# A one-layer decoder on eight cores: later clears, weights rounded beside the mixer, five items of tile 0 first, three up banks, and holds of GpSimd

## The chip, the cores and the metric

One Trainium2 chip. The same program runs on 8 cores, each on one of 8 sequences. The metric is the device time of the slowest core, in microseconds (us), as the median of the runs.

## What is computed

The reference, cut to what matters, for one sequence of 256 tokens with 256 features:

```python
# mixer
xz = (layernorm(x) * ln_g + ln_b) @ W_in.T + b_in;  x_proj, z = split(xz);  z = silu(z)
B_proj = x_proj @ W_B.T * dt.mean()
x_mean = causal_conv(B_proj, mean over d of A_bar ** t)       # 16 states
x = layernorm(2 * x + ((x_mean @ W_C.T + D_skip * x_proj) * z) @ W_out.T + b_out)
# attention, 8 heads of 32, k = v = ctx
ig, fg = [x, ctx, ctx] @ igate_w.T + igate_b, [x, ctx, ctx] @ fgate_w.T + fgate_b
log_D = cumsum(logsigmoid(fg))[s] - cumsum(logsigmoid(fg))[t] + ig[t],  t <= s
C = (q @ k.T / sqrt(32)) * exp(log_D - max(log_D))
h = C @ v / (max(|sum(C)|, exp(-max(log_D))) + 1e-6);  x = layernorm(x + headnorm(h) * norm_w)
# experts: top 2 of 6 by sigmoid, and a shared one
y = sum_e ge[:, e] * ((silu(x @ ew1[e].T) * (x @ ew3[e].T)) @ ew2[e].T) + shared(x)
out = layernorm(x + y)
```

All is float32. The experts' products are made of two rounded parts of each operand (a high part in fp32r and the rest), three matmuls for one.

## The kernel before, in words

The tokens are two tiles of 128 (t = 0, 1). Nothing is planned by a program: `build` writes each engine's list by hand, each engine works its list in order, and semaphores tie them. All DMAs are on SyncE's queue.

*Front.* SyncE (line 274 on) loads the columns, x, the projection weights, the small weights, `wc`, `row`, `ctx_t`, `wout`; then it waits for the decay means, stores them (line 286), waits for that, and loads the Toeplitz blocks `toep` (line 290), `ctb`, the keys `kbd` (line 296, after GpSimd's clear of line 350), waits for `toep`, and loads the experts' weights `raw[0]` to `raw[6]` (line 303, 768 KB each, four slots). VectorE makes the log of the decays (line 625), the powers, and the statistics of x (line 594); GpSimd the reciprocal roots (line 346); TensorE projects (line 1016), sums the convolution (line 1058) and projects out (line 1083). VectorE normalises into `x1` (lines 698 and 606).

*Weights.* An expert e has three parts m (up a, up b, down). ScalarE rounds `raw` into `wh` (`expert_hi`, line 451), GpSimd takes the rest into `wl` (`expert_lo`, line 374, two instructions to a part). Both are placed by hand between other steps, in the order of e and m.

*Attention.* For each tile TensorE turns x1 (`turn_x1`, line 1102), ScalarE copies it (`copy_q`, line 470), TensorE forms the gates (`gates`, line 1109), ScalarE takes exp and ln, and VectorE runs the gate chain: `forget_least` (709), `log_forget` (716), `cumulate` (723), `gate` (729), `running_max` (735), `gate_lo` (741), `max_lo` (747), `max_log` (752). Six units (tile, key block, parity) follow: `scores` (1118) and `log_decays` (1129, 1134) on TensorE, `decay` (497) on ScalarE, `weigh` (757) on VectorE, `numerators` (1148) on TensorE; units 0 and 1 are tile 0, 2 to 5 tile 1. Then `copy_num` (763), `turn_sums` (1166), the head norm (773 to 813; its scale is a power on GpSimd, line 382, for tile 1), and the second layer norm into `acc`. `turn2` (1190), `x2_hi` (523) and `x2_lo` (823) give the two parts of x2; `logits` (1201) and `gating` (837 to 853, with a power on GpSimd, line 387) give the experts' shares.

*Experts.* ITEMS (line 62) lists 14 pairs (expert, tile), expert 0 being the shared one. Item i goes through `up(i)` (lines 1214 to 1218) into one of two banks, `silu` (529), `hidden` (866), `turn_hidden` (1226), `hidden_hi` (535), `hidden_lo` (872) and `down(i)` (1239 to 1241). Buffers of `sil`, `hbuf`, `hh` and `hl` are two deep. In the loop TensorE does `up(i)`, `down(i - 2)`, `turn_hidden(i - 1)`. Tile 1's first `up` needs its `x2_lo`; each item but those of expert 0 needs its tile's shares. The last layer norm and the stores follow.

## Time and profile before

| | us |
|---|---|
| runs | 101.8, 102.09, 100.4: median 101.8 |
| the profiled execution, its own time | 100.44 |
| its span, core 1, the slowest | 98.7 |
| spans of cores 0 to 7 | 96.5, 98.7, 95.0, 98.6, 94.5, 96.8, 95.2, 96.5 |
| TensorE busy, core 1 | 79.1 (80%) |
| VectorE, ScalarE, GpSimd busy, core 1 | 58.0, 42.1, 47.5 |

The span runs from the first to the last instruction of one core; some 1.7 us of the own time lie around it. Matmuls are pipelined and their ends are modelled. In a timeline a row is one instruction, or several alike (x8) with the time from the first to the last end. PE is TensorE, DVE VectorE, ACT ScalarE, POOL GpSimd, SPq the queue of SyncE.

### The profile page before, as it was taken

What the parts mean: (1) busy time and instruction counts of PE and PEld (TensorE: products, weight loads), DVE (VectorE), ACT (ScalarE), POOL (GpSimd) and SP (SyncE); (2) the same over time, 40 slices, a digit from 0 to 9 for tenths busy, and PEclk for the clock granted to TensorE, in tenths of its full rate; (3) what the DMA queues carried; (4) which work ended last, traced back from release to release, by engine and by line L of the source; (5) the groups of instructions that cost most, each with busy time, mean ns of one, the idle gap of its engine ahead of it and who ended that gap; (6) DMA issues with size and microseconds to landing.
All of it is one profiled execution on the core that took longest, in us unless ns stands there. A gap on an engine that the chain in (4) does not pass through costs nothing.

```text
span 98.7 us, 1608 instructions; the slowest of 8 cores (94.5 to 98.7 us)
## 1 busy us (share of the span) xinstructions
PE 79.1 (80%) x531; PEld 61.6 (62%) x531; DVE 58.0 (59%) x162; ACT 42.1 (43%) x98; POOL 47.5 (48%) x92
## 2 busy tenths in 40 slices
PE   4917999799896957999998837694979999995520
PEld 1206378578595655997767625584858888884410
DVE  3699841755769997797228577307862444444541
ACT  5138161875245564766607231233219933333100
POOL 5845600000699994059391487008935998000220
PEclk9998557999999999999999999999999999999998
DMA  0899019989991182700170000000000000000011
GB/s 17 161 297 335 32 27 310 132 252 316 276 364 42 27 291 30 284 15 0 35 284 7 0 0 0 0 0 0 0 0 0 0 7 0 3 0 0 0 53 53
DMA packets 3656, 9.01 MB, mean 91 GB/s; under 512 B 560, under 2 KB 1984, under 8 KB 3648
## 3 DMA queue, kind: packets, MB, share of 16 engines
q1 hardware_dynamic: 3648, 8.91, 30.1%
q8 instruction: 4, 0.07, 0.3%
q14 instruction: 4, 0.03, 0.1%
HBM read 8.63 MB, written 0.28 MB: 90 GB/s over the span
## 4 chain that ended last, share of the span: by engine, by line
PE 54%; DVE 25%; issue 8%; POOL 4%; DMA 2%; ACT 2%; POOLq 1%; DVEq 0%
PE ps L1214 5%; PE ps L1215 5%; PE ps L1218 5%; PE ps L1016 4%; PE ps L1148 3%; PE ps L1239 3%; PE ps L1118 3%; PE ps L1241 2%; DVE log_a L625 2%; PE ps L1240 2%; PE ps L1226 2%; DMA col<-in_cols 2%; DVE fcum L723 2%; PE ps L1201 2%; PE ps L1083 2%
## 5 line engine op out<-in xcount | busy, mean ns | idle before, releaser
L374 POOL TENSOR_TENSOR wl<-raw,wh 128x256 fp32r<-128x256 f32 x42 | 30.4, 754 | 2.6 <-ACT wh L451 2.5
L346 POOL TENSOR_TENSOR rstd<-rstd,minus_half 128x1 f32<-128x1 f32 x8 | 4.4, 553 | 33.3 <-DVE rstd L602 33.2
L1214 PE MATMUL ps<-wh,xh 128*128 128x512 f32 x28 | 12.3, 439 | 1.7 <-POOL wl L374 1.7
L1239 PE MATMUL ps<-wh,hh 128*128 128x256 f32 x28 | 8.4, 300 | 5.7 <-DVE hl L872 5.7
L451 ACT ACTIVATE wh<-raw 128x512 fp32r<-128x512 f32 x21 | 12.2, 623 | 1.8 <-DMA raw<-in_moe_w 1.8
L529 ACT ACTIVATE sil<-ps 128x256 f32<-128x256 f32 x14 | 5.3, 382 | 15.8 <-PE ps L1218 15.8
L1215 PE MATMUL ps<-wl,xh 128*128 128x512 f32 x28 | 11.1, 395 | 0.0
L866 DVE SCALAR_TENSOR_TENSOR hbuf<-sil,ge,ps 128x256 f32<-128x256 f32 x12 | 5.8, 481 | 7.9 <-ACT sil L529 7.7
L1239 PEld LDWEIGHTS ps<-wh,hh 128*128 128x128 f32 x28 | 5.3, 188 | 7.9 <-issue 6.6
L872 DVE TENSOR_TENSOR hl<-ps,hh 128x256 fp32r<-128x256 f32 x14 | 5.9, 423 | 5.7 <-ACT hh L535 5.7
L535 ACT ACTIVATE hh<-ps 128x256 fp32r<-128x256 f32 x14 | 5.4, 383 | 8.6 <-PE ps L1226 8.4
L1218 PE MATMUL ps<-wh,xl 128*128 128x512 f32 x28 | 8.8, 395 | 0.0
L1118 PE MATMUL ps<-q_t,kbd 128*128 128x128 f32 x48 | 6.6, 281 | 2.0 <-DVE g L729 2.0
L1241 PE MATMUL ps<-wl,hh 128*128 128x256 f32 x28 | 7.9, 281 | 0.0
L1240 PE MATMUL ps<-wh,hl 128*128 128x256 f32 x28 | 7.9, 281 | 0.0
L1118 PEld LDWEIGHTS ps<-q_t,kbd 128*128 128x128 f32 x48 | 5.8, 192 | 2.3 <-DVE g L729 2.3
L1214 PEld LDWEIGHTS ps<-wh,xh 128*128 128x128 f32 x28 | 5.3, 188 | 3.0 <-POOL wl L374 1.9
L978 PE MATMUL ps<-still 128*128 128x512 bf16 x15 | 6.1, 563 | 1.2 <-DVE still L609 1.2
L387 POOL TENSOR_TENSOR pe__157<-base_e,nlg 128x6 f32<-128x6 f32 x2 | 2.7, 1332 | 7.6 <-DVE nlg L839 7.6
L1218 PEld LDWEIGHTS ps<-wh,xl 128*128 128x128 f32 x28 | 5.3, 189 | 1.2
L1016 PE MATMUL ps<-xt,win 128*128 128x256 f32 x16 | 5.8, 516 | 0.0
L1215 PEld LDWEIGHTS ps<-wl,xh 128*128 128x128 f32 x28 | 5.3, 189 | 0.7
(190 smaller groups left out, 171.9 us busy)
## 6 DMA issues: line engine op xcount, KB each, us to landing
raw<-in_moe_w SPq DMA_DIRECT2D x7, 768.0 KB, 6.2
win<-in_win_t SPq DMA_DIRECT2D x1, 512.0 KB, 5.4
toep<-arev SPq DMA_DIRECT2D x2, 256.0 KB, 3.0
sw<-in_smallw SPq DMA_DIRECT2D x1, 334.0 KB, 6.6
row<-in_rows SPq DMA_DIRECT2D x1, 259.0 KB, 6.2
x_tm<-in_x SPq DMA_DIRECT2D x1, 256.0 KB, 3.0
cx_t<-in_ctx_t SPq DMA_DIRECT2D x1, 256.0 KB, 6.4
wout<-in_wout_t SPq DMA_DIRECT2D x1, 256.0 KB, 6.6
```

The lines of the kernel that those rows point to most:

```text
L374: ins = gp.tensor_tensor(wl[e][:, m, c], raw[:, e % RAW_SLOTS, m, c], wh[e][:, m, c].bitcast(F32), ALU.subtract)
L451: sc.activation(wh[e][:, m], raw[:, e % RAW_SLOTS, m], ACT.Copy).then_inc(s_wh, 1)
L872: v.tensor_tensor(hl[:, i % 2], turned(HIDDEN, i % 2), hh[:, i % 2].bitcast(F32), ALU.subtract).then_inc(s_hl, 1)
L978: te.matmul(ps[:, b, :], still[:, 0:P], still[:], start=True, stop=True)
L1016: return te.matmul(o, win[:, c, j * P:(j + 1) * P], xt[:, c, :], start=c == 0, stop=c == KC - 1)
L1118: last_ = te.matmul(ps[:, SCORES[u], i * P:(i + 1) * P], kbd[:, hg, hi_, k * P:(k + 1) * P], q_t[:, hg, t * P:(t + 1) * P], start=True, st ...
L1214: te.matmul(o, xh[:, c, tile], wh[e][:, 0:2, c, :], start=c == 0, stop=False)
L1215: te.matmul(o, xh[:, c, tile], wl[e][:, 0:2, c, :], start=False, stop=False)
L1218: last_ = te.matmul(o, xl[:, c, tile], wh[e][:, 0:2, c, :], start=False, stop=c == KC - 1)
L1239: te.matmul(o, hh[:, i % 2, f], wh[e][:, 2, f, :], start=False, stop=False)
L1240: te.matmul(o, hl[:, i % 2, f], wh[e][:, 2, f, :], start=False, stop=False)
L1241: last_ = te.matmul(o, hh[:, i % 2, f], wl[e][:, 2, f, :], start=False, stop=e == NE and f == KC - 1)
```

## The change

SyncE loads `raw[0]` ahead of the decay means' store; `wout`, `ctx_t` and `raw[1]` follow `toep`. GpSimd clears `xwin`, `gh`, `mh` and `kbd` (now in two instructions) only when VectorE's four masks are made, and adds `gw_ctx` after that. `expert_hi(0, (0,))` stands ahead of the mixer's windows, the rest of expert 0 and all of expert 1 ahead of `copy_q(0)`, the first part of expert 2 between `copy_q(0)` and `copy_q(1)`. GpSimd does the low parts of expert 0 and one part of expert 1 ahead of the first layer norm's roots, then waits for tile 0's `max_lo`, and again for tile 0's normalised x2. The low parts come in the order LOWS. ITEMS begins with five items of tile 0; `up` has three banks; `down` lags three items in the loop. The router's four small matmul pairs become four of 12 columns, and VectorE adds the halves. Units are weighed and summed ahead of the second gate chain's last steps. Each engine's list is put in another order to match.

```diff
...
 DECAYS = 4
-ITEMS = [(0, 0), (1, 0), (2, 0), (3, 0), (0, 1), (1, 1), (2, 1), (4, 0), (3, 1), (5, 0), (4, 1), (6, 0), (5, 1), (6, 1)]
+ITEMS = [(0, 0), (1, 0), (2, 0), (3, 0), (4, 0), (0, 1), (1, 1), (2, 1), (5, 0), (3, 1), (6, 0), (4, 1), (5, 1), (6, 1)]
+LOWS = [(0, 0), (0, 1), (0, 2), (1, 0), (1, 1), (1, 2), (2, 0), (2, 1), (3, 0), (3, 1), (4, 0), (4, 1), (2, 2), (3, 2),
+        (4, 2)] + [(e, m) for e in (5, 6) for m in range(3)]
+def lows(e, *parts):
+    return 1 + max(LOWS.index((e, m)) for m in parts)
...
     X2T, LG_COL = (0, 0), 2 * P
-    UP, HIDDEN, DOWN = (2, 3), (4, 7), (6, 5)
+    UP, HIDDEN, DOWN = [2, 3, 5] + [2, 3, 1] * 4, (4, 7), (6, 5)
...
             sp.dma_start(row[:], rows.partition_broadcast(P)).then_inc(s_row, 16)
-            sp.dma_start(cx_t[:], ctx_t.rearrange("(c p) n -> p c n", p=P)).then_inc(s_cxt, 16)
-            sp.dma_start(wout[:], wout_t).then_inc(s_wout, 16)
+            sp.dma_start(raw[:, 0], moe_w[0]).then_inc(s_raw[0], 16)
...
                     .then_inc(s_toep[i], 16)
+            sp.dma_start(wout[:], wout_t).then_inc(s_wout, 16)
+            sp.dma_start(cx_t[:], ctx_t.rearrange("(c p) n -> p c n", p=P)).then_inc(s_cxt, 16)
+            sp.dma_start(raw[:, 1], moe_w[1]).then_inc(s_raw[1], 16)
             sp.dma_start(ctb[:], ctx.rearrange("(t p) d -> p t d", p=P)).then_inc(s_ctb, 16)
             cxv = ctx_t.rearrange("(c h p) n -> p c h n", h=HG, p=DH)
-            sp.wait_ge(s_kz, 3)
+            sp.wait_ge(s_kz, 2 + KC)
             for h in range(HG):
...
                 sp.wait_ge(s_toep[i], 16)
-            for e in range(NE + 1):
+            for e in range(2, NE + 1):
                 if e >= RAW_SLOTS:
-                    sp.wait_ge(s_wl, 3 * (e - RAW_SLOTS + 1))
+                    sp.wait_ge(s_wl, lows(e - RAW_SLOTS, 0, 1, 2))
                 sp.dma_start(raw[:, e % RAW_SLOTS], moe_w[e]).then_inc(s_raw[e], 16)
...
             select(head_rows[:], s_hrow, 2, 1.0, ALU.not_equal, -LO, [[-1, NH]], 1)
-            gp.memset(gh[:].bitcast(F32), 0.0).then_inc(s_kz, 1)
-            gp.memset(mh[:].bitcast(F32), 0.0).then_inc(s_kz, 1)
...
-            gp.memset(xwin[:], 0.0).then_inc(s_xwz, 1)
-            gp.memset(kbd[:], 0.0).then_inc(s_kz, 1)
             pool.wait_ge(s_half, 1)
...
                 rsqrt(0, t)
-            pool.wait_ge(s_sw, 16)
-            gp.tensor_tensor(gw_ctx[:], gw[:, KC:2 * KC, :], gw[:, 2 * KC:3 * KC, :], ALU.add).then_inc(s_gwc, 1)
             gp.memset(ones[:], 1.0).then_inc(s_ones, 1)
...
             gp.memset(picked[:], -5.0).then_inc(s_pad8, 1)
+            pool.wait_ge(s_masks, 4)
+            gp.memset(xwin[:], 0.0).then_inc(s_xwz, 1)
+            gp.memset(gh[:].bitcast(F32), 0.0).then_inc(s_kz, 1)
+            gp.memset(mh[:].bitcast(F32), 0.0).then_inc(s_kz, 1)
+            for c in range(KC):
+                gp.memset(kbd[:, c], 0.0).then_inc(s_kz, 1)
+            pool.wait_ge(s_sw, 16)
+            gp.tensor_tensor(gw_ctx[:], gw[:, KC:2 * KC, :], gw[:, 2 * KC:3 * KC, :], ALU.add).then_inc(s_gwc, 1)
             def expert_lo(e, parts=(0, 1, 2)):
...
-                pool.wait_ge(s_gate[t], 2)
+                pool.wait_ge(s_gate[t], 3)
                 gp.tensor_tensor(pe_[:, t], base_e[:], nlg[:, t], ALU.pow).then_inc(s_pexp, 1)
...
-            for t in range(T):
-                rsqrt(1, t)
+            expert_lo(0)
+            expert_lo(1, (0,))
+            rsqrt(1, 0)
+            rsqrt(1, 1)
             pool.wait_ge(s_e, 2)
...
             gp.tensor_tensor(wr2[:, :, 1, :], wr, wr2[:, :, 0, :].bitcast(F32), ALU.subtract).then_inc(s_wr, 1)
-            expert_lo(0, (0,))
             pool.wait_ge(s_vm, 1)
...
-            expert_lo(0, (1, 2))
-            expert_lo(1)
+            pool.wait_ge(s_ml, 1)
+            expert_lo(1, (1, 2))
+            expert_lo(2, (0, 1))
             rsqrt(2, 0)
-            expert_lo(2)
+            pool.wait_ge(ln[2]["normed"], 1)
+            expert_lo(3, (0, 1))
             router_exp(0)
-            expert_lo(3, (0,))
+            expert_lo(4, (0,))
             head_scale(1)
-            expert_lo(3, (1,))
+            expert_lo(4, (1,))
+            expert_lo(2, (2,))
             rsqrt(2, 1)
             expert_lo(3, (2,))
+            expert_lo(4, (2,))
             router_exp(1)
-            for e in range(4, NE + 1):
+            for e in range(5, NE + 1):
                 expert_lo(e)
...
+            expert_hi(0, (0,))
             act.wait_ge(s_dtmc, 1)
...
             sc.preload_act_table_set("natural_log_exp_and_others")
-            expert_hi(0)
+            expert_hi(0, (1, 2))
+            expert_hi(1)
...
                 act.wait_ge(s_row_step[t], 4)
-                act.wait_ge(s_kz, 3)
+                act.wait_ge(s_kz, 2)
                 sc.activation(gh[0:GR, t * P:(t + 1) * P], g[:, t * P:(t + 1) * P], ACT.Copy).then_inc(s_gh, 1)
...
                     act.wait_ge(s_h, i - 1)
-                sc.activation(sil[:, i % 2, :], ps[:, UP[i % 2], 0:D], ACT.Silu).then_inc(s_sil, 1)
+                sc.activation(sil[:, i % 2, :], ps[:, UP[i], 0:D], ACT.Silu).then_inc(s_sil, 1)
...
             copy_q(0)
+            expert_hi(2, (0,))
             copy_q(1)
...
             max_hi(0)
-            expert_hi(1, (0, 1))
+            expert_hi(2, (1, 2))
             decay(0)
...
             exp_max(0)
+            copy_exp_max(0)
             gate_hi(1)
-            expert_hi(1, (2,))
+            squares(0)
             max_hi(1)
-            copy_exp_max(0)
-            squares(0)
-            expert_hi(2, (0,))
+            expert_hi(3, (0,))
             head_guess()
...
             decay(3)
-            expert_hi(2, (1,))
+            expert_hi(3, (1,))
             decay(4)
-            expert_hi(2, (2,))
+            expert_hi(3, (2,))
             x2_hi(0)
...
             copy_exp_max(1)
-            expert_hi(3, (0,))
+            expert_hi(4, (0,))
             squares(1)
+            hidden_hi(0)
             silu(1)
-            hidden_hi(0)
-            expert_hi(3, (1, 2))
+            expert_hi(4, (1,))
             silu(2)
             hidden_hi(1)
-            expert_hi(4, (0,))
             silu(3)
             hidden_hi(2)
+            silu(4)
+            hidden_hi(3)
             x2_hi(1)
-            for i in range(4, len(ITEMS)):
+            expert_hi(4, (2,))
+            hidden_hi(4)
+            for i in range(5, len(ITEMS)):
                 silu(i)
-                hidden_hi(i - 1)
-                if i == 4:
-                    expert_hi(4, (1, 2))
-                if i in (6, 7):
-                    expert_hi(i - 1)
+                if i > 5:
+                    hidden_hi(i - 1)
+                if i in (5, 6):
+                    expert_hi(i)
             hidden_hi(len(ITEMS) - 1)
...
                                                 ALU.mult, ALU.subtract))
+                    then(v.tensor_tensor(nlg[:, t], nlg[:, t], ps[:, X2T[t], LG_COL + NE:LG_COL + 2 * NE],
+                                         ALU.subtract))
                     then(v.tensor_scalar(nlg[:, t], nlg[:, t], 88.0, -88.0, ALU.min, ALU.max))
...
-                def finish():
+                def rank():
                     dve.wait_ge(s_pexp, t + 1)
...
                                                 ALU.add, ALU.add))
+                def finish():
                     then(v.match_replace(rest[:, t], picked[:, t], pr[:, t], 0.0))
...
-                return begin, finish
+                return begin, rank, finish
...
                     dve.wait_ge(s_ht, i - 1)
-                b = ps[:, UP[i % 2], D:2 * D]
+                b = ps[:, UP[i], D:2 * D]
                 if e == 0:
...
             log_forget(1)
+            weigh(0)
             cumulate(1)
+            weigh(1)
             gate(1)
-            weigh(0)
-            weigh(1)
+            gate_lo(1)
+            copy_num(0)
             running_max(1)
-            copy_num(0)
-            gate_lo(1)
-            max_lo(1)
             largest_norm(0)
...
             variance(0)
-            max_log(1)
+            max_lo(1)
             newton()
...
             add_eps(2, 0)
+            max_log(1)
+            normalise(2, 0, r2, acc)
             weigh(2)
-            normalise(2, 0, r2, acc)
             weigh(3)
...
             weigh(4)
-            begin0, finish0 = gating(0)
-            begin1, finish1 = gating(1)
+            begin0, rank0, finish0 = gating(0)
+            begin1, rank1, finish1 = gating(1)
             weigh(5)
...
             copy_num(1)
-            finish0()
-            hidden(1)
+            rank0()
             largest_norm(1)
...
             hidden_lo(0)
+            finish0()
+            hidden(1)
+            hidden(2)
+            hidden_lo(1)
             scale_heads(1)
...
             add_eps(2, 1)
-            hidden(2)
-            normalise(2, 1, r2, acc)
-            hidden_lo(1)
             hidden(3)
             hidden_lo(2)
+            normalise(2, 1, r2, acc)
+            hidden(4)
+            hidden_lo(3)
             x2_lo(1)
             begin1()
-            hidden(4)
-            hidden_lo(3)
+            hidden_lo(4)
+            hidden(5)
+            rank1()
             finish1()
...
             last = len(ITEMS) - 1
-            for i in range(5, last + 1):
+            for i in range(6, last + 1):
                 hidden(i)
                 hidden_lo(i - 1)
+            hidden_lo(last)
             scaled3(0)
-            hidden_lo(last)
+            scaled3(1)
             normalise3(0)
-            scaled3(1)
             normalise3(1)
...
                 if t:
-                    pe.wait_ge(s_gate[0], 1)
+                    pe.wait_ge(s_gate[0], 2)
                 for c in range(KC):
...
                     for part in (xh, xl):
-                        for a in range(2):
-                            last_ = te.matmul(ps[:, X2T[t], LG_COL:LG_COL + NE], part[:, c, tile], wr2[:, c, a],
-                                              start=c + a == 0 and part is xh, stop=c + a == KC and part is xl)
+                        last_ = te.matmul(ps[:, X2T[t], LG_COL:LG_COL + 2 * NE], part[:, c, tile],
+                                          wr2[:, c].rearrange("p a e -> p (a e)"),
+                                          start=c == 0 and part is xh, stop=c == KC - 1 and part is xl)
                 last_.then_inc(s_lg, 1)
...
                 tile = slice(t * P, (t + 1) * P)
-                o = ps[:, UP[i % 2], :].rearrange("p (m f) -> p m f", m=2)
-                pe.wait_ge(s_wl, e * 3 + 2)
+                o = ps[:, UP[i], :].rearrange("p (m f) -> p m f", m=2)
+                pe.wait_ge(s_wl, lows(e, 0, 1))
                 pe.wait_ge(s_x2h, t + 1)
-                if i >= 2:
-                    pe.wait_ge(s_h, i - 1)
+                if i == 2:
+                    pe.wait_ge(s_n[1], 2)
+                if i == 5:
+                    pe.wait_ge(s_hn, 2)
+                if i >= 3:
+                    pe.wait_ge(s_h, i - 2)
                 for c in range(KC):
...
                 o = ps[:, DOWN[t], 0:D]
-                pe.wait_ge(s_wl, e * 3 + 3)
+                pe.wait_ge(s_wl, lows(e, 2))
                 pe.wait_ge(s_hl, i + 1)
...
             turn_x1(1)
+            gates(1)
             pe.wait_ge(s_kbd, 16 * HG)
             scores(0)
-            gates(1)
             scores(1)
...
             log_decays(1)
-            pe.wait_ge(s_row_step[1], 4)
-            scores(4)
             pe.wait_ge(s_vc, 1)
...
             numerators(1)
+            pe.wait_ge(s_row_step[1], 4)
+            scores(4)
             turn_sums(0)
...
             sum_squares(0)
+            scores(2)
+            scores(3)
             log_decays(2)
             log_decays(3)
-            scores(2)
             log_decays(4)
-            scores(3)
             log_decays(5)
...
             numerators(4)
+            numerators(5)
             up(1)
-            numerators(5)
             turn_hidden(0)
...
             down(0)
+            up(3)
             turn_hidden(1)
-            up(3)
+            up(4)
+            turn_hidden(2)
             down(1)
-            turn_hidden(2)
+            turn_hidden(3)
+            down(2)
             turn2(1)
-            down(2)
-            turn_hidden(3)
-            up(4)
+            turn_hidden(4)
             logits(1)
+            residual3(1)
+            up(5)
             down(3)
-            residual3(1)
-            turn_hidden(4)
-            for i in range(5, len(ITEMS)):
+            turn_hidden(5)
+            up(6)
+            for i in range(7, len(ITEMS)):
                 up(i)
-                if i >= 6:
-                    down(i - 2)
-                    turn_hidden(i - 1)
+                down(i - 3)
+                turn_hidden(i - 1)
             last = len(ITEMS) - 1
+            turn_hidden(last)
+            down(last - 2)
             down(last - 1)
-            turn_hidden(last)
             down(last)
...
```

## Rows read from the trace of the kernel before

**Rows 1.** Cores: span and mean granted TensorE clock

```profile
core 1: 98.7 us, clock 0.961
```

**Rows 2.** Windows, core 1: length, busy PE, PEld, DVE, ACT, POOL, then granted clock

```profile
7.00:13.00 6.00, 5.06 (x21) 2.85 (x22) 5.40 (x20) 3.45 (x9) 2.75 (x14) 0.68 0.50 171
52.00:74.00 22.00, 16.35 (x96) 13.25 (x95) 13.43 (x45) 7.07 (x18) 10.96 (x14) 1.00 0.00 1
```

**Rows 3.** VectorE timeline, core 1, then core 2: start, length, operation

```profile
3.79 2.36 DVE L625 TENSOR_SCALAR log_a<-log_a 128x32 f32<-128x32 f32 x1
...
3.38 0.18 DVE L625 TENSOR_SCALAR log_a<-log_a 128x32 f32<-128x32 f32 x1
```

**Rows 4.** GpSimd timeline, core 1

```profile
4.31 1.80 POOL L350 MEMSET kbd<- 128x2048 f32 x1
75.04 8.38 POOL L374 TENSOR_TENSOR wl<-raw,wh 128x256 fp32r<-128x256 f32 x12 [2.52 <-ACT wh L451]
```

**Rows 5.** TensorE timeline, core 1, then core 2

```profile
12.65 3.60 PE L1016 MATMUL ps<-xt,win 128*128 128x256 f32 x8
...
9.41 1.97 PE L1016 MATMUL ps<-xt,win 128*128 128x256 f32 x8 [0.32 <-DVE xt L654]
```

**Rows 6.** Core 6: SyncE's queue, then its TensorE, then its ScalarE

```profile
8.94 0.33 SPq L286 DMA_DIRECT2D arev<-decay_rows  x1
11.84 0.80 SPq L290 DMA_DIRECT2D toep<-arev  x2
...
15.52 0.65 PE L1058 MATMUL ps<-toep,xwin 128*32 128x128 f32 x16 [1.46 <-DMA toep<-arev]
...
22.66 1.67 ACT L451 ACTIVATE wh<-raw 128x512 fp32r<-128x512 f32 x3 [5.97 <-DMA raw<-in_moe_w]
25.59 0.39 ACT L470 ACTIVATE q_t<-ps 128x256 f32<-128x256 f32 x1 [0.99 <-PE ps L1102]
```

**Rows 7.** VectorE timeline, core 1, the gate chains and the numerators' copies

```profile
28.70 0.34 DVE L709 TENSOR_SCALAR fm<-ps,col 40x128 f32<-40x128 f32 x1 [0.73 <-ACT fe L474]
29.43 1.15 DVE L723 TENSOR_TENSOR_SCAN fcum<-ones,ls 40x128 f32<-40x128 f32 x1
31.46 0.64 DVE L741 TENSOR_TENSOR gh<-g,gh 8x128 fp32r<-8x128 f32 x1
34.36 0.83 DVE L723 TENSOR_TENSOR_SCAN fcum<-ones,fcum,ls 40x128 f32<-40x128 f32 x1
38.16 0.56 DVE L763 COPY num_t<-ps 128x384 f32<-128x384 f32 x1 [0.64 <-PE ps L1151]
38.75 0.28 DVE L741 TENSOR_TENSOR gh<-g,gh 8x128 fp32r<-8x128 f32 x1
51.87 0.56 DVE L763 COPY num_t<-ps 128x384 f32<-128x384 f32 x1 [1.93 <-PE ps L1151]
```

**Rows 8.** The page's line of DMA traffic, 40 slices of 2.47 us

```profile
GB/s 17 161 297 335 32 27 310 132 252 316 276 364 42 27 291 30 284 15 0 35 284 7 0 0 0 0 0 0 0 0 0 0 7 0 3 0 0 0 53 53
```

**Rows 9.** Chain that ended last, core 1: start, length, what

```profile
44.92 0.24 PE ps L1190 x2
48.09 0.98 PE ps L1201 x8
...
80.79 0.22 PE ps L1226 x2
83.11 0.22 PE ps L1226 x2
```

**Rows 10.** VectorE timeline, core 1: one small step beside GpSimd

```profile
69.81 0.65 DVE L848 SCALAR_TENSOR_TENSOR share<-best 128x1 f32<-128x1 f32 x1
```

**Rows 11.** TensorE timeline, core 1, in brackets the idle time before

```profile
58.79 0.50 PE L1214 MATMUL ps<-wh,xh 128*128 128x512 f32 x1 [1.69 <-POOL wl L374]
67.89 0.36 PE L1239 MATMUL ps<-wh,hh 128*128 128x256 f32 x1 [1.34 <-DVE hl L872]
...
91.34 0.36 PE L1239 MATMUL ps<-wh,hh 128*128 128x256 f32 x1 [1.02 <-DVE hl L872]
```

## The prediction

> **What bounds the kernel now.** I read the cores first. The slowest is core 1 with 98.7 us [rows 1]; the others took 94.5 to 98.6. Then core 1 by stretches [rows 2]: from 52.0 to 74.0 TensorE works 16.35 of 22.00 us, so it idles 5.65 us in the experts' first half. Then the timelines of single engines, and the chain that ended last, which from 74 us on is TensorE alone, item after item. So the kernel has four parts: a front whose length differs by core, an attention chain of small steps, an experts' stage with holes, and a dense one.
>
> The front of core 1. The instruction of line 625 took 2.36 us, and 0.18 us on core 2 where it began 0.4 us sooner [rows 3]. It ended with GpSimd's clear of the keys, which ran from 4.31 to 6.11 [rows 4]: it waited for it. Behind it TensorE idled, its granted clock fell to 0.68 in the stretch from 7 to 13 us [rows 2], that is, it was partly at 1.2 GHz, and the eight projection matmuls took 3.60 us against 1.97 on core 2 [rows 5]. Core 6 shows what bounds the other fronts: the convolution waits 1.46 us for `toep`, and ScalarE waits 5.97 us for `raw[0]` before it may copy q [rows 6]. Thus the gate chain (line 709) begins at 28.70 on core 1 [rows 7], and 0.66 us after `copy_q(1)` of 25.59, at 26.25, on core 6 [rows 6].
>
> **The sum, step by step.** Times are those of a core as late as any in the new kernel, on the clock of the span.
>
> *1. Front: gate chain at 27.7 instead of 28.70.* The clears no longer stand beside line 625: core 1 loses its 2.2 us of stall and the 1.6 us of slow matmuls, and is then a core like 2 or 6. But then the DMAs decide. `raw[0]` is 768 KB and takes the place of 512 KB ahead of the decay means' store; core 6's store is issued at 8.94 and its `toep` only at 11.84 [rows 6], 2.9 us later, because it stands behind what was issued before. 256 KB more at about 0.32 MB per us (the slices of 316 to 364 GB/s [rows 8]) is 0.8 us: `toep` lands at about 16.4 instead of 15.5, and the convolution with it. Behind it come `wout` and `ctx_t` (0.52 MB, 1.65 us), `raw[1]` (2.4), `ctb` (0.8), the keys (small pieces: 2.4, since `ctb`, keys and `raw[0]` took 7 us from 15.5 to 22.66) and `raw[2]` (2.4): `raw[2]` lands at about 26.1 to 26.4. `expert_hi(2, (0,))` now stands ahead of `copy_q(1)` in ScalarE's list and waits for it: 26.4 + 0.62 (one instruction of line 451) + 0.66 = 27.7. Bounds: 25.9 where GpSimd decides instead (six low parts of 0.70 us (8.38 for twelve [rows 4]) from 17.6, plus `raw[1]`'s own landing, put the first root at 22.5, and core 6's steps follow), 29 where the keys cost as much again.
>
> *2. First gate chain to `copy_num(0)`: from 9.46 us (28.70 to 38.16 [rows 7]) to 8.7.* GpSimd is held, so line 741 should take 0.28, as it does at 38.75 with GpSimd idle, not 0.64, and line 723 0.83, as at 34.36, not 1.15 [rows 7]. Lines 747 and 752 are of line 741's kind and I give each 0.4 to 0.5 too: 1.6 us less in all. Not all arrives: `scores(5)` and `log_decays(0)` (1.1 us each) then end at 32.0, `decay` 0.6, `weigh(0)` 0.65, `cumulate(1)` 0.83, `weigh(1)` 0.65, `gate(1)` 0.36, `gate_lo(1)` 0.64 (GpSimd works again): `copy_num(0)` at 36.4. Without the hold's effect it would be 37.
>
> *3. `copy_num(0)` to `turn2(0)`: 6.7 us, as before* (38.16 to 44.92 [rows 7, 9]). Head norm and the eight matmul groups of tile 1 are the same; the normalise is shorter, but TensorE ends last. 43.1.
>
> *4. `turn2(0)` to `copy_num(1)`: 6.95 to 5.0.* The eight matmuls of line 1201 took 0.98 [rows 9]; four take 0.49. The added VectorE step is 0.2, beside `numerators(4)`. `numerators(5)` no longer waits for `up(1)` (1.41). 48.1.
>
> *5. `copy_num(1)` to the end of `logits(1)`: 14.7 us (51.87 [rows 7] to 66.56) to 13.4.* The chain: power 1.33 and five `rank` steps (2.1, since beside GpSimd some take 0.65 [rows 10]), four norm steps 0.8, `up(2)` 1.41 from 51.4, `down(0)` 0.70, `up(3)` 1.41, `turn_hidden(1)` 0.22, `hidden_hi` and `hidden_lo` 0.85: 56.0; VectorE stands at that `hidden_lo(1)` though the head scale (1.65) is ready at 53.4. Then scale to epsilon 1.85, root 0.56, `hidden(3)`, `hidden_lo(2)` and the normalise 1.75: `turn2(1)` at 59.6, its two parts 1.3, `logits(1)` 0.49 and switching: 61.5. The wait of 1.69 us for a low part at 58.79 [rows 11] goes, since `up(4)` needs one that is done at 54.8.
>
> *6. From there to the last matmul: 27.9 to 23.5.* One item takes 83.11 - 80.79 = 2.32 us [rows 9], 1.41 up, 0.70 down, 0.22 turn. Left are 9 ups, 11 downs, 9 turns and 0.35: 22.7. The waits of 1.34 and 1.02 (the latter twice) go [rows 11]: while tile 1's shares are made, `up(5)`, `down(3)`, `up(6)`, `up(7)` and `down(4)` are there to run, and three banks let `up` run ahead; at the end `down(11)` and `down(12)` cover the last item's steps but 0.3. I leave 0.8 us of waits. GpSimd's last low parts then come 1.3 us before they are needed. 85.0.
>
> *Edits costed at nothing.* The moved clears (0.26 + 0.31 + 0.31 + 1.80 us) and the `gw_ctx` add run from about 11 to 14 us, where VectorE reads PSUM or idles; `xwin` is first among them and is wanted last at 13, and SyncE comes to the keys at about 15. Were they in a VectorE step's way as at line 625, the front would lose up to 2.2 us, hidden by `toep` for the first 1.5. `expert_hi(0, (0,))` (0.6) lies in ScalarE's wait for the windows' sums, unless `raw[0]` lands after 13; it is then ahead of `toep` anyway. The wait for `max_lo(0)` holds back two parts of expert 1 and two of 2, whose first user is `up(1)` at 48; the second hold keeps the low parts of expert 3, wanted at 53.5, until 42.3. `down` one item later needs `hh` and `hl` for longer: `hidden_hi(i)` waits for `down(i - 2)`, which the loop has just done.
>
> *7. The tail* stays 4.2 us (94.47 to 98.7); the two stores now start closer together, worth 0 to 0.3.
>
> Sum: 98.7 - 1.0 - 0.75 - 0 - 1.95 - 1.3 - 4.4 - 0 = 89.3 us of span, and 91.0 with the 1.7 that lie around the span of the 100.44 execution. The runs' median, 101.8, is 1.4 above that execution. I carry over 1.0 of it, since the stall at line 625 is a matter of tenths in the arrival of the first DMA and so may be part of the spread: **92.0 us**.
>
> A rule beside step 1. Line 625 waited through the rest of one clear and two more whole ones up to 6.15 [rows 3, 4]. The Trainium skill (SBUF — State Buffer, "Who interferes with whom") says that GpSimd and VectorE's two-port instructions lock a shared pair of ports, each for one whole instruction. By that alone the wait would end with the clear that ran at 3.79, some 0.3 us on, and core 1 would have about 2 us less to gain; the trace's 2.36 us decides here (but see D), and splitting the keys' clear in two then buys nothing.
>
> **Rivals.** *A: the weights' transfers hold ScalarE longer.* The same place as in step 1, but the keys and `raw[1]` are slower, and `raw[2]` lands at 29. For it: core 6 already waits 5.97 us for a weight; against: it is one transfer of 2.4 us. Each us is a us of the result: 92.0 + 2.6 = 94.6.
>
> *B: the holes stay.* The new lists may only move TensorE's idle time from 52 to 74 us, because VectorE's list is in order and blocked steps take 0.65 [rows 10] where such a step alone takes 0.2. Then the 5.65 us of [rows 2] remain where I kept about 2: 95.6, and up to 1.6 more if the clock falls there as it did in the front (3.60 for 1.97 [rows 5]). For it: I have VectorE standing 2.6 us at `hidden_lo(1)`. Against: the wait at 67.89 and those at the end have a plain cause that is gone.
>
> *C, slower: the held GpSimd becomes the bound.* From 30.9 it still has 34 low-part instructions (24.5 us at 0.72) and 6.2 us of powers and roots, and it idles at each hold. I have it end 1.3 us ahead of `up(10)`'s need. From there each us of lateness is a us; the kernel is slower than before only if GpSimd comes 11 us late, for instance if the hold on the normalised x2 and the powers of tile 1 pile up in line: 103 us. Against: its busy share is 48%.
>
> *D: line 625's wait is not the clears'.* Were a wait no longer than one clear, as that rule has it, another cause would keep the 2.36 us [rows 3], and core 1 would start its gate chain at about 28.7 as now, 1.0 behind step 1: 93.0. Against: the wait ends within 0.04 us of the keys' clear [rows 3, 4].
>
> **Chances.** Forecast 0.57; A 0.15; B 0.20; C 0.03; D 0.05. The forecast's own range is 90.0 to 94.0: step 1 has -1.8 and +1.3, the carried 1.0 may be 0 or 1.4. A and B reach to 97. The range is 89.8 to 97.0. Within 2% (what a measurement of this kernel can just tell from no change) begins at 99.8: the part of B in which step 2 fails too. Faster 0.93, same 0.04, slower 0.03.
>
> **What would show it.** Right: line 625 at 0.18 on every core; the spans of the cores within 2 us; ScalarE waiting for `raw[2]` ahead of `copy_q(1)`; lines 741, 747 and 752 at 0.28 in the first chain; `copy_num(1)` 5.0 us after `turn2(0)`; TensorE idle under 3 us from `up(2)` on, and no wait over 0.4 in the last items. Wrong: line 709 later than 28.7 on the slowest core; `up` waiting for line 374; a granted clock under 0.9 in a stretch after 50 us; a convolution that waits for `toep` until after 18 us.

## The result, and the profile after

The changed kernel takes 96.19 us (95.6 to 96.44, 4 runs) against 101.61 for the kernel before, measured beside it: a ratio of 0.950 with a 95% interval of 0.940 to 0.960. I had predicted 92.0 with a range of 89.8 to 97.0. So the sign and the range hold, but the gain is 5.4 us where 9.8 (from 101.8) was forecast. Some executions are slower through a disturbance outside the kernel (most often one die at a lower clock); the profiled ones of runs 4 and 5 are such, the ratios of these two runs rest on one undisturbed execution each, and runs 2 and 12 have two, so there I read stretches of single cores and give run 12 no interval.

The cores, with span and mean granted clock [rows 1]:

```profile
core 3: 94.7 us, clock 0.943
...
core 7: 91.4 us, clock 0.981
```

Core 3 is now the slowest. Its windows [rows 2]; behind the busy times stand granted clock, DMA share and GB/s:

```profile
7.00:13.00 6.00, 5.14 (x27) 3.67 (x28) 3.68 (x15) 2.73 (x6) 3.94 (x17) 1.00 0.67 235
31.00:36.00 5.00, 5.00 (x26) 5.00 (x25) 3.08 (x10) 2.29 (x7) 2.45 (x4) 0.50 0.07 28
52.00:74.00 22.00, 20.37 (x141) 16.80 (x137) 15.73 (x53) 9.57 (x24) 16.68 (x21) 1.00 0.12 36
```

The first row lost its slow clock and the last its holes (1.6 us idle instead of 5.65). The middle one is new: from 31 to 36 us TensorE works all the time at 0.50, that is 1.2 GHz.

The start of core 3 answers to [rows 3 to 5] (line 645 was line 625, line 1044 was line 1016):

```profile
3.76 0.18 DVE L645 TENSOR_SCALAR log_a<-log_a 128x32 f32<-128x32 f32 x1
...
11.38 1.84 POOL L377 MEMSET kbd<- 128x1024 f32 x2
...
9.65 1.97 PE L1044 MATMUL ps<-xt,win 128*128 128x256 f32 x8 [0.32 <-DVE xt L674]
```

The rest of its front answers to [rows 6]: SyncE's queue, then TensorE, ScalarE, GpSimd and VectorE.

```profile
9.17 0.32 SPq L293 DMA_DIRECT2D arev<-decay_rows  x1
12.93 0.80 SPq L297 DMA_DIRECT2D toep<-arev  x2
...
14.25 0.43 SPq L300 DMA_DIRECT2D cx_t<-in_ctx_t  x1
...
15.71 2.69 SPq L306 DMA_DIRECT2D kbd<-in_ctx_t  x4
18.50 18.34 SPq L313 DMA_DIRECT2D raw<-in_moe_w  x4
...
16.02 0.43 PE L1086 MATMUL ps<-toep,xwin 128*32 128x128 f32 x8 [1.73 <-DMA toep<-arev]
16.62 0.43 PE L1086 MATMUL ps<-toep,xwin 128*32 128x128 f32 x8 [0.17 <-DMA toep<-arev]
...
26.52 0.69 PE L1130 MATMUL ps<-ident,x 128*128 128x128 f32 x2 [3.14 <-DVE x L626]
...
28.65 0.63 PE L1130 MATMUL ps<-ident,x 128*128 128x128 f32 x2
...
31.50 5.03 PE L1146 MATMUL ps<-q_t,kbd 128*128 128x128 f32 x24
...
23.25 1.67 ACT L467 ACTIVATE wh<-raw 128x512 fp32r<-128x512 f32 x3 [4.72 <-DMA raw<-in_moe_w]
29.57 0.63 ACT L467 ACTIVATE wh<-raw 128x512 fp32r<-128x512 f32 x1 [1.95 <-DMA raw<-in_moe_w]
30.11 0.37 ACT L488 ACTIVATE q_t<-ps 128x256 f32<-128x256 f32 x1
...
23.96 1.41 POOL L385 TENSOR_TENSOR wl<-raw,wh 128x256 fp32r<-128x256 f32 x2 [3.09 <-ACT wh L467]
25.33 0.55 POOL L354 TENSOR_TENSOR rstd<-rstd,minus_half 128x1 f32<-128x1 f32 x1
...
25.91 0.54 DVE L626 TENSOR_SCALAR x<-ps,mv,rstd 128x256 f32<-128x256 f32 x1 [3.59 <-POOL rstd L354]
```

Read it from the bottom. VectorE waits 3.59 us for GpSimd's root; GpSimd makes a low part of expert 1 ahead of the root, and its high part waits until 23.25 for `raw[1]`. TensorE idles 3.14 us meanwhile, and behind that its clock is at 1.2 GHz: 24 score matmuls take 5.03 us, and 2.84 on core 7, whose transposes of x1 waited only 0.17. Five cores have slow scores: 3.87 to 5.20 us on cores 1, 2, 3, 4 and 6. Then `expert_hi(2, (0,))` waits 1.95 us for `raw[2]` ahead of the second copy of q. This last wait costs core 3 less than it seems: the transposes of tile 1 end at 29.28 (28.65 + 0.63), so without it the copy could have started 0.8 us sooner. On cores 0, 2 and 7 the second copy does not wait for `raw[2]` at all, on cores 1, 4, 5 and 6 it waits 1.1 to 2.6 us. The chain that ended last names the same transfer, and further on the logits with four matmuls [rows 9]:

```profile
18.50 11.05 DMA raw<-in_moe_w
...
48.22 0.24 PE ps L1218 x2
...
51.39 0.54 PE ps L1228 x4
```

The page's line of traffic, in slices of 2.37 us, shows the transfers run without a pause from 14 to 31 us [rows 8]:

```profile
GB/s 9 140 262 324 254 19 250 202 301 267 281 384 240 70 0 8 324 0 0 3 7 0 0 0 7 0 226 106 0 0 0 0 0 10 0 0 0 0 0 111
```

From the page's list of transfers, the time of `ctx_t` from issue to landing, which puts its landing at 20.3:

```profile
cx_t<-in_ctx_t SPq DMA_DIRECT2D x1, 256.0 KB, 6.0
```

The gate chains on VectorE answer to [rows 7] (line 729 was 709, 743 was 723, 761 was 741, 783 was 763):

```profile
30.76 0.34 DVE L729 TENSOR_SCALAR fm<-ps,col 40x128 f32<-40x128 f32 x1 [2.22 <-ACT fe L492]
31.48 0.42 DVE L743 TENSOR_TENSOR_SCAN fcum<-ones,ls 40x128 f32<-40x128 f32 x1
32.77 0.28 DVE L761 TENSOR_TENSOR gh<-g,gh 8x128 fp32r<-8x128 f32 x1
...
38.13 0.69 DVE L777 SCALAR_TENSOR_TENSOR cmat<-ps,dec 128x512 f32<-128x512 f32 x1 [3.62 <-ACT dec L515]
41.18 0.56 DVE L783 COPY num_t<-ps 128x384 f32<-128x384 f32 x1
53.03 0.56 DVE L783 COPY num_t<-ps 128x384 f32<-128x384 f32 x1
```

The chain's steps became short (line 743 was 1.15, line 761 was 0.64), and VectorE then stands 3.62 us: what the chain gained, TensorE's slow scores took.

From 54 us on, these are all of TensorE's waits [rows 11]:

```profile
63.06 0.44 PE L1258 MATMUL ps<-ident,hbuf 128*128 128x128 f32 x2 [0.67 <-DVE hbuf L890]
65.68 0.25 PE L1228 MATMUL ps<-wr,xh 128*128 128x12 f32 x1 [0.73 <-DVE xl L843]
69.12 0.44 PE L1258 MATMUL ps<-ident,hbuf 128*128 128x128 f32 x2 [0.23 <-DVE hbuf L888]
89.50 0.36 PE L1271 MATMUL ps<-wh,hh 128*128 128x256 f32 x1 [0.34 <-DVE hl L896]
```

**Where the gain came from, and what ate of it.** Line 709 of the kernel before started at 24.0 to 28.7 us on the eight cores; line 729 of the changed kernel, the same step, starts at 28.4 to 31.5. On the slowest core the front is 2.1 us longer (30.76 for 28.70), and on core 2 5.5 us (29.40 for 23.95). What lies behind it shrank from 70.0 us (98.7 - 28.70) to 63.9 (94.7 - 30.76). The change is thus a gain of 6.1 us from the gate chain on, less a loss in the front.

### The profile page after: what moved, and what is told of

The parts are those of the page before. It is cut to its first block, busy times and chain, and to the rows that moved or that the text cites. A ratio compares the mean times of both kernels' runs of the same rounds, so it can differ in the third digit from the quotient of the medians.

```text
span 94.7 us, 1599 instructions; the slowest of 8 cores (91.4 to 94.7 us)
## 1 busy us (share of the span) xinstructions
PE 78.4 (83%) x523; PEld 62.7 (66%) x523; DVE 53.4 (56%) x164; ACT 42.3 (45%) x98; POOL 46.9 (49%) x93
## 3 DMA queue, kind: packets, MB, share of 16 engines
q1 hardware_dynamic: 3648, 8.91, 30.4%
## 4 chain that ended last, share of the span: by engine, by line
PE 53%; DMA 18%; DVE 12%; SPq 5%; issue 4%; ACT 4%; POOLq 1%; POOL 1%; DVEq 0%; ACTq 0%
DMA raw<-in_moe_w 12%; PE ps L1146 8%; PE ps L1246 7%; PE ps L1250 6%; PE ps L1247 6%; DMA arev<-decay_rows 4%; PE ps L1258 3%; SPq L306 3%; PE ps L1271 2%; PE ps L1176 2%; DMA col<-in_cols 2%; PE ps L1273 2%; PE ps L1272 2%; PE ps L1162 2%; PE ps L1157 2%
## 5 line engine op out<-in xcount | busy, mean ns | idle before, releaser
L385 POOL TENSOR_TENSOR wl<-raw,wh 128x256 fp32r<-128x256 f32 x42 | 29.6, 738 | 12.1 <-ACT wh L467 7.7
L354 POOL TENSOR_TENSOR rstd<-rstd,minus_half 128x1 f32<-128x1 f32 x8 | 4.4, 554 | 25.5 <-DVE rstd L622 25.4
L1146 PE MATMUL ps<-q_t,kbd 128*128 128x128 f32 x48 | 8.2, 342 | 0.0
L1146 PEld LDWEIGHTS ps<-q_t,kbd 128*128 128x128 f32 x48 | 7.9, 258 | 0.2 <-DVE g L749 0.2
L1006 PE MATMUL ps<-still 128*128 128x512 bf16 x15 | 5.6, 530 | 1.3 <-DVE still L629 1.3
L1258 PE MATMUL ps<-ident,hbuf 128*128 128x128 f32 x28 | 5.6, 280 | 1.0 <-DVE hbuf L890 0.7
L515 ACT ACTIVATE dec<-ps 128x512 f32<-128x512 f32 x6 | 3.6, 597 | 5.6 <-PE ps L1162 5.4
L777 DVE SCALAR_TENSOR_TENSOR cmat<-ps,dec 128x512 f32<-128x512 f32 x6 | 3.9, 679 | 3.6 <-ACT dec L515 3.6
```

What stands on the lines that cost most here:

```text
L385: ins = gp.tensor_tensor(wl[e][:, m, c], raw[:, e % RAW_SLOTS, m, c], wh[e][:, m, c].bitcast(F32), ALU.subtract)
L1146: last_ = te.matmul(ps[:, SCORES[u], i * P:(i + 1) * P], kbd[:, hg, hi_, k * P:(k + 1) * P], q_t[:, hg, t * P:(t + 1) * P], start=True, st ...
L1258: last_ = te.transpose(turned(HIDDEN, i % 2)[:, f, :], hbuf[:, i % 2, f * P:(f + 1) * P], ident[:])
```

## The experiments

Ratios are to the kernel before. "The front" is the time up to line 729, or the line that answers to it.

**1. The clears alone**, on the kernel before; the sum `gw_ctx` moves with them.

```
-            gp.memset(gh[:].bitcast(F32), 0.0).then_inc(s_kz, 1)
-            gp.memset(mh[:].bitcast(F32), 0.0).then_inc(s_kz, 1)
...
-            gp.memset(xwin[:], 0.0).then_inc(s_xwz, 1)
-            gp.memset(kbd[:], 0.0).then_inc(s_kz, 1)
...
+            pool.wait_ge(s_masks, 4)
+            gp.memset(xwin[:], 0.0).then_inc(s_xwz, 1)
+            gp.memset(gh[:].bitcast(F32), 0.0).then_inc(s_kz, 1)
+            gp.memset(mh[:].bitcast(F32), 0.0).then_inc(s_kz, 1)
+            for c in range(KC):
+                gp.memset(kbd[:, c], 0.0).then_inc(s_kz, 1)
```

> The kernel before with one part of the change: GpSimd's clears of the windows, gate parts and keys (the keys in two) stand behind the four masks, nothing else is moved. My theory, that line 625's 2.36 us on cores 1 and 3 was the wait for the clears: the line takes 0.18 us on every core, cores 1 and 3 lose their lead and the slowest span falls from 98.7 to about 96.7 (cores 0, 5 and 7 took 96.5 to 96.8), so the time is 0.98 of before, about 2 us less. Rival, that another cause held the line: some core still shows about 2.4 us there, ratio 1.00.

Measured: 99.73 us, 0.981 (0.966 to 0.997). The line takes 0.18 us on all eight cores, and the front ends at 24.5 to 27.2 (24.0 to 28.7 before). The slowest span is 97.9, 1.2 above my 96.7. So the wait was the clears', and this part is worth about 2 us; the interval leaves room for 0.3 to 3.5. It also shows the front without the moved transfers and rounding: the latest core is ready 1.2 us ahead of the earliest of the changed kernel (28.4 to 31.5).

**2. `raw[0]` behind `toep`**, on the changed kernel; the first high part goes back behind the mixer.

```
-            sp.dma_start(raw[:, 0], moe_w[0]).then_inc(s_raw[0], 16)
...
             sp.dma_start(wout[:], wout_t).then_inc(s_wout, 16)
+            sp.dma_start(raw[:, 0], moe_w[0]).then_inc(s_raw[0], 16)
...
-            expert_hi(0, (0,))
...
-            expert_hi(0, (1, 2))
+            expert_hi(0)
```

> The changed kernel with the transfer of raw[0] put back behind toep and wout in SyncE's list, and ScalarE's first weight part back behind the mixer; all else stays. Theory 1, that raw[0] ahead of the decay means' store delays the store's landing and that toep is late on cores 0, 5 and 7 for it: toep is issued 2.5 us after the store at most (3.5 to 3.75 now), the convolution starts at 15 to 16 on every core, but raw[1] and raw[2] land as late as now, since the bytes ahead of them are the same, so the gate chain (line 729 of the changed kernel) starts at 29 to 31 as now and the time is 0.98 to 1.01 of the changed kernel, or 0.93 to 0.96 of the kernel before. Rival, that the late toep of cores 0, 5 and 7 comes from what is issued behind it (raw[1], the keys): the convolution still starts after 18 on some cores.

Measured: 98.29 us in the median of four (96.75, 97.19, 99.39 and 99.88), 0.953 (0.936 to 0.969), so the changed kernel's time within the noise. The convolution starts between 14.4 and 15.3 on every core, but the front ends at 30.1 to 31.4: theory 1. Alone, an earlier `toep` buys nothing, since the weights' transfers hold the next steps: the first root still runs at 25.6 to 26.8, behind the low part that needs `raw[1]`.

**3. The weights behind the first chain**, on the changed kernel.

```
-            expert_lo(1, (0,))
             rsqrt(1, 0)
...
-            expert_lo(1, (1, 2))
+            expert_lo(1)
...
-            expert_hi(1)
...
-            expert_hi(2, (0,))
             copy_q(1)
...
             max_hi(0)
-            expert_hi(2, (1, 2))
+            expert_hi(1, (0, 1))
             decay(0)
```

The other parts of experts 1 to 3 follow in the gaps of the first chain.

> The changed kernel with the weights' rounding taken out of the way of the first steps behind the mixer: GpSimd makes the first low part of expert 1 behind the two roots and the hold, ScalarE makes expert 1's and 2's high parts behind the first gate chain's steps; the queue of transfers is as in the changed kernel. Theory 1, that raw[1] (through GpSimd's root) and raw[2] (through the second copy of q) set the front: the root runs at 21.7 instead of 25.3 on core 3, TensorE's idle of 3.1 us there goes and its clock stays at 2.4 GHz, line 729 starts when ctx has landed, at 25.2 to 26.5, on cores 1, 2, 3, 4, 6; cores 0, 5, 7 stay at 29 to 31 for their late toep. The slowest span is then core 0's, 92.5 to 93: 1.5 to 2 us less than the changed kernel's 94.7. Rival: the experts' stage then waits for the later parts and gives it back, no gain at all, seen as waits of up for wl.

Measured: 93.45 us, 0.918 (0.905 to 0.931), some 3 us better than the changed kernel. Core 3:

```profile
22.91 0.38 ACT L486 ACTIVATE q_t<-ps 128x256 f32<-128x256 f32 x1 [5.16 <-PE ps L1130]
24.28 0.38 ACT L486 ACTIVATE q_t<-ps 128x256 f32<-128x256 f32 x1 [0.99 <-PE ps L1130]
...
24.95 0.34 DVE L729 TENSOR_SCALAR fm<-ps,col 40x128 f32<-40x128 f32 x1 [0.73 <-ACT fe L490]
```

No copy of q waits for a weight now, and the front ends at 24.95 instead of 30.76; this core's span is 86.4. Cores 1, 3, 5, 6 and 7 end their front at 24.4 to 25.9, cores 0, 2 and 4, whose second `toep` came at 18.1 to 19.8, at 30.1 to 30.8. That is two groups, as theory 1 has it, though not on the cores it named, and no experts' wait appeared.

The late group loses more than the transfer's lateness. On core 4 the second half of the convolution starts at 18.12, 2.2 us behind core 3's 15.89, and the front ends 5.2 us later. The clock is the rest: TensorE waited 1.76 and 1.48 us at the convolution, and behind it ran at 1.2 GHz. Core 4, then core 3:

```profile
18.00:24.00 6.00, 5.88 (x21) 4.43 (x22) 2.11 (x5) 0.24 (x1) 2.76 (x4) 0.50 0.95 273
...
18.00:24.00 6.00, 5.53 (x34) 4.39 (x32) 3.90 (x11) 0.38 (x1) 4.28 (x10) 1.00 0.92 266
```

The changed kernel has the same on cores 0, 5 and 7, whose second `toep` took 5.2 to 6.1 us to land: their clock from 18 to 24 us is 0.58, 0.72 and 0.72. And on core 6 of this run the keys come at 27.1, TensorE waits 1.20 us for them, and the scores take 4.33 us.

**4. TensorE kept busy**, on the changed kernel.

```
             gates_ctx(1)
+            keep_awake(DECAY_SUM, 12)
```

> The changed kernel with twelve idle matmuls of zeros (3 us) for TensorE behind the gates' context part, ahead of the transposes of x1; they write a bank that nobody reads any more. Theory 1, that TensorE's wait of 3.1 us there lets the granted clock fall and that the first scores (4.83 us for 24 matmuls on core 3, 2.84 on core 7) and the gate chain are slow for it: the clock stays at 2.4 GHz through 27 to 36 us on cores 1, 2, 3, 4, 6, the stretch from line 729 to copy_num(0) falls from 10.4 to 8.1 us, and the slowest span falls by 1.5 to 2.3 us, unless cores 0 or 5, whose toep is late, are pushed later by up to 3 us of idle matmuls (they then are the slowest, at 94 to 96). Rival, that the clock falls for another reason: the stretch stays at 10.4 us and the clock at 0.5.

Measured: 95.87 us, 0.940 (0.923 to 0.957). On core 3 the twelve matmuls fill 23.64 to 26.4, the 24 scores take 2.84 us instead of 5.03, and from line 729 to `copy_num(0)` it is 8.1 us instead of 10.4. Cores 0, 1, 4 and 6 have 2.84 us too. On cores 2, 5 and 7 the scores still take 3.8 to 4.2 us: there TensorE waited 1.6 to 2.3 us for the second copy of q, behind `raw[2]`, and the clock is below full in the stretch that follows. Core 3, which had no such wait in this execution, then core 5:

```profile
31.00:36.00 5.00, 4.04 (x54) 3.26 (x52) 3.48 (x8) 2.90 (x8) 4.52 (x7) 1.00 0.09 18
...
31.00:36.00 5.00, 5.00 (x34) 4.83 (x32) 2.28 (x7) 2.51 (x7) 3.37 (x5) 0.78 0.03 12
```

So it is idle time that the clock falls behind, the first wait or the second one, though core 0 waited 2.07 us at the second and kept its clock. Core 3 lost both waits here, so its two shares are not told apart. A gain in the time is not shown (the changed kernel's 0.950 lies in the interval), and the front is as long as before (28.2 to 30.4).

**5. Both of 2 and 3**, with expert 0's low parts behind the hold as well.

```
-            expert_lo(0)
             rsqrt(1, 0)
...
             pool.wait_ge(s_ml, 1)
+            expert_lo(0)
             expert_lo(1)
-            expert_lo(2, (0, 1))
+            expert_lo(2, (0,))
             rsqrt(2, 0)
             pool.wait_ge(ln[2]["normed"], 1)
+            expert_lo(2, (1,))
```

> Both earlier edits together, on the changed kernel: raw[0] stands behind toep and wout in SyncE's list, and no weight of the experts is rounded between the mixer and the first gate chain, expert 0's low parts included (they go behind GpSimd's hold). My theory, that the front has exactly two holds, toep late behind raw[0] (cores 0, 2, 4 of the run with the weights behind) and copies and roots waiting for raw[1] and raw[2] (all cores of the run with raw[0] behind): the convolution starts at 14.4 to 15.8 and line 729 at 24.4 to 26.0 on every core, the spans are 86 to 87.5 and the time is 88 to 89.5 us, ratio to before 0.865 to 0.885. Rival: raw[0] is now the transfer that the copy of q waits for, or GpSimd, with four more low-part instructions behind the hold, makes up wait: 91 to 93, about the time with the weights behind.

Measured: 94.22 us, 0.926 (0.918 to 0.934): my theory fell. With `raw[0]` and `raw[1]` ahead of it, `ctx` landed late (VectorE's sum over it waits 1.7 to 3.7 us on cores 2 to 6), and ScalarE waited 2.4 to 3.5 us for `raw[0]` there. On core 5 the scores waited 2.27 us for the keys and took 5.49 us. On core 0 `toep` took 5.6 and 8.0 us from issue to landing though `raw[0]` was behind it. That the transfers' order binds is tested by the next run.

**6. The queue in the order of need**, on run 5.

```
             sp.dma_start(wout[:], wout_t).then_inc(s_wout, 16)
-            sp.dma_start(raw[:, 0], moe_w[0]).then_inc(s_raw[0], 16)
             sp.dma_start(cx_t[:], ctx_t.rearrange("(c p) n -> p c n", p=P)).then_inc(s_cxt, 16)
-            sp.dma_start(raw[:, 1], moe_w[1]).then_inc(s_raw[1], 16)
+            sp.dma_start(raw[:, 0], moe_w[0]).then_inc(s_raw[0], 16)
...
-            for e in range(2, NE + 1):
+            for e in range(1, NE + 1):
```

> As the run before this one, with the queue in the order of need: wout, ctx_t, raw[0], ctx, the keys, raw[1]. Theory 1, that after toep the transfers land in the order of the queue at 0.25 to 0.3 MB per us: ctx and the keys land 2.5 us sooner, raw[1] 1.5 us later, and since the gate chain is then bound by steps of the engines (mixer to line 729 9.3 us) it starts at 24.4 on every core, the same time or up to 0.8 us less than the run before this one. Rival: raw[1] comes too late for expert 1's parts and the experts' stage waits for them: 1 to 2 us more.

Measured: 91.82 us, 0.900 (0.893 to 0.907), 2.4 us less than run 5, three times what I gave at most. The front ends at 24.5 to 26.9 and the spans lie within 87.5 to 89.7. The bytes are the same; only their order changed.

**7. Two banks for `up`**, on the changed kernel.

```
-    UP, HIDDEN, DOWN = [2, 3, 5] + [2, 3, 1] * 4, (4, 7), (6, 5)
+    UP, HIDDEN, DOWN = [2, 3] * 7, (4, 7), (6, 5)
...
-                if i >= 3:
-                    pe.wait_ge(s_h, i - 2)
+                if i >= 2:
+                    pe.wait_ge(s_h, i - 1)
```

> The changed kernel with two banks for up instead of three: up(i) waits for hidden(i - 2). My prediction put part of the gain of its steps 5 and 6 (14.7 to 13.4 and 27.9 to 23.5 us) down to the third bank. Theory 1, that the bank matters where ups stand close together, ahead of the gates of tile 1, and not in the regular part, where the hidden layer two items back is long done: copy_num(1) to the end of logits(1) grows from 13.2 by 0.5 to 1.5 us, the rest stays at 24 us, ratio to before 0.955 to 0.97. Rival, that the bank carries the dense part: the rest goes back towards 27.9 us and the time to 98 to 100.

Measured: 96.96 us, 0.954 (0.948 to 0.960). `copy_num(1)` to the end of `logits(1)` takes 13.3 us on every core and 13.2 on every core of the changed kernel, and the rest is unchanged (24.2). Core 1, to be read beside core 3 of the changed kernel, where the same two rows start at 53.03 and 65.68:

```profile
53.03 0.56 DVE L783 COPY num_t<-ps 128x384 f32<-128x384 f32 x1
...
65.80 0.25 PE L1228 MATMUL ps<-wr,xh 128*128 128x12 f32 x1 [0.72 <-DVE xl L843]
```

Both theories fell: the third bank is worth 0.1 us.

**8. GpSimd not held**, on the changed kernel.

```
-            pool.wait_ge(s_ml, 1)
...
-            pool.wait_ge(ln[2]["normed"], 1)
```

> The changed kernel without GpSimd's two holds (the waits for the last step of the first gate chain and for the normalised x2); its list keeps its order. Theory 1, that VectorE's small steps wait beside GpSimd's low parts: lines 761, 767 and 772 take 0.5 to 0.75 us in the first chain instead of 0.28, line 743 0.8 instead of 0.42, the chain from line 729 of tile 0 to that of tile 1 grows from 3.05 to about 4.5 us, copy_num(0) and the end come 0.7 to 1.5 us later, time 96.8 to 97.7, ratio to before 0.955 to 0.97. Rival, that the holds cost as much as they give, since wl comes later with them: no difference within 0.5 us.

Measured: 96.46 us, 0.943 (0.935 to 0.952). Core 3:

```profile
32.72 0.83 DVE L741 TENSOR_TENSOR_SCAN fcum<-ones,ls 40x128 f32<-40x128 f32 x1
...
34.42 0.64 DVE L759 TENSOR_TENSOR gh<-g,gh 8x128 fp32r<-8x128 f32 x1
34.99 0.81 DVE L765 SCALAR_TENSOR_TENSOR mh<-mx,mh 8x128 fp32r<-8x128 f32 x1
```

The steps are slow again and the chain from one tile's first step to the other's takes 3.9 to 5.1 us instead of 3.05, as theory 1 said. But `copy_num(0)` still comes 8.0 to 9.2 us behind the chain's start on seven cores (10.4 on core 1), where the changed kernel has 8.1 to 10.4, and the time is the same: TensorE's scores end as late as the chain. The mechanism is theory 1's, the price is the rival's.

**9. `down` one item nearer**, on the changed kernel.

```
                 up(i)
-                down(i - 3)
+                down(i - 2)
                 turn_hidden(i - 1)
...
-            turn_hidden(last)
-            down(last - 2)
             down(last - 1)
+            turn_hidden(last)
             down(last)
```

> The changed kernel with down one item nearer to its up again from item 6 on (up(i), down(i - 2), turn_hidden(i - 1), as in the kernel before), with three banks. Theory 1, that the distance is what removed TensorE's waits for the low part of the hidden layer (5.7 us in seven waits on core 1 of before from 45 us on, 0.3 us on core 3 of the changed kernel): several waits of 0.3 to 1.3 us at the first matmul of down come back behind logits(1), the stretch from there to the last matmul grows from 24.1 by 1 to 3 us, ratio to before 0.96 to 0.98. Rival, that the five items of tile 0 in front removed them and down may stand anywhere: no more than 0.5 us.

Measured: 98.8 us, 0.967 (0.956 to 0.979). TensorE's waits of core 4 from 66 us on:

```profile
89.65 0.36 PE L1271 MATMUL ps<-wh,hh 128*128 128x256 f32 x1 [1.02 <-DVE hl L896]
91.83 0.36 PE L1271 MATMUL ps<-wh,hh 128*128 128x256 f32 x1 [1.02 <-DVE hl L896]
```

The two last waits of the kernel before are back, to the hundredth [rows 11], and nothing else. From the end of `logits(1)` to the last matmul it is 26.1 us instead of 24.2 on all cores but one (26.3). The two waits are 2.0 of the 3.9 us that core 1 of before waited for low parts of the hidden layer behind 66 us. The other two waits stayed away, so neither the place of `down` nor (run 10) the third bank removed them; the items' new order is the likely cause, and no run isolates it. Theory 1 holds for the last two items only.

**10. Both edits of 7 and 9**, on the changed kernel.

> Both reversals of the experts' stage together, two banks and down one item nearer. If each edit covers for the other, this loses more than the sum of the two alone (two banks alone gave no loss): over 1 us more than the run with down nearer. If the third bank is worth nothing in any order, it equals the run with down nearer within 0.5 us.

Measured: 99.1 us, 0.966 (0.956 to 0.976), that is run 9. The stretch before `logits(1)` ends is again 13.3 us for 13.2, so the third bank is worth 0.1 us in either order.

**11. `toep` guarded**, on run 3.

```
-            sp.dma_start(raw[:, 1], moe_w[1]).then_inc(s_raw[1], 16)
+            for i in range(2):
+                sp.wait_ge(s_toep[i], 16)
             sp.dma_start(ctb[:], ctx.rearrange("(t p) d -> p t d", p=P)).then_inc(s_ctb, 16)
...
-            for e in range(2, NE + 1):
+            for e in range(1, NE + 1):
```

> The kernel with the weights behind, and in addition SyncE waits for both toep transfers before it issues ctx, the keys and raw[1] (in that order); only wout and ctx_t stand behind toep in the queue. raw[0] stays ahead of the decay means' store. Theory, that toep landed 5 to 6 us after its issue on cores 0, 2 and 4 because raw[1] and the keys' small pieces were in the queue with it: toep lands within 3.5 us of its issue on every core, the convolution starts before 16.5 and line 729 at 24.4 to 26 everywhere, the slowest span is 87 to 88, the time 88.5 to 90. Rival, that toep is late for another reason (raw[0] ahead of it, other cores' traffic): some cores still start the convolution after 18, time 92 to 94.

Measured: 91.54 us, 0.895 (0.887 to 0.902), 1.5 us above my range. `toep` now lands at most 4.7 us after its issue (5.9 and 6.0 on two cores of run 3), so what stands behind it in the queue was a part. The edit also puts `raw[1]` behind `ctx` and the keys, as run 6 did, so the gain in the time is not the guard's alone. But on core 0 it is issued at 12.69, where run 6 has 10.90 on core 3: `raw[0]` still lies ahead of the store. The front ends at 24.5 to 28.5. Each theory has a share.

**12. Expert 0's low parts early**, on run 6, by taking out the first hold; its high parts go behind the first copy of q, and the later high parts move back by one or two.

```
-            pool.wait_ge(s_ml, 1)
...
-            expert_hi(0)
...
             copy_q(0)
+            expert_hi(0, (0,))
             copy_q(1)
...
             forget_ln(1)
+            expert_hi(0, (1,))
```

> The kernel with the queue by need, without GpSimd's first hold, and with expert 0's high parts behind the first copy of q. There copy_q(0) waited about 1 us for raw[0], and from copy_num(0) to turn2(0) it took 7.8 us where the kernel with the weights behind took 6.8, with GpSimd's low parts running until 38 us beside VectorE's head norm. Theory 1, that small steps of VectorE are slow beside the low parts: line 729 starts 1 us sooner, the low parts of expert 0 run from 25 us on, all seven parts end by 36, and copy_num(0) to turn2(0) falls back to 7.0 to 7.3; against that the first gate chain loses 0.3 to 0.7. Slowest span 87.5 to 88.5 (89.7 without the edit), time 90 to 91. Rival, that the 7.8 us have another cause: turn2(0) stays 7.8 behind copy_num(0) and the time does not fall.

Measured: 91.5 us in the median of four (90.03 to 92.73). The front ends at 23.8 to 25.5, spans are 86.1 to 88.3. VectorE's head norm, in run 6 and then here, both on core 0:

```profile
35.70 0.58 DVE L814 TENSOR_TENSOR corr<-guess 128x8 f32<-128x8 f32 x1
36.32 0.66 DVE L816 SCALAR_TENSOR_TENSOR corr<-corr,var 128x8 f32<-128x8 f32 x1
37.01 0.66 DVE L818 SCALAR_TENSOR_TENSOR rr<-corr,guess 128x8 f32<-128x8 f32 x1
```

```profile
35.15 0.59 DVE L817 TENSOR_TENSOR corr<-guess 128x8 f32<-128x8 f32 x1
35.77 0.17 DVE L819 SCALAR_TENSOR_TENSOR corr<-corr,var 128x8 f32<-128x8 f32 x1
35.97 0.17 DVE L821 SCALAR_TENSOR_TENSOR rr<-corr,guess 128x8 f32<-128x8 f32 x1
```

GpSimd's low parts run until 37.65 in the first and until 35.7 in the second, and the steps behind take 0.17. `copy_num(0)` to `turn2(0)` falls from 7.8 to 6.9 us (from 7.3 on cores 2, 5, 6 and 7): theory 1. Against that the first gate chain to `copy_num(0)` grows from 8.1 to 8.6 us on core 0, as expected. Runs 6, 11 and 12 are the best versions tried, some 5 us below the changed kernel, and I can't tell them apart.

## Why the prediction was right and where it failed

By its own terms, on core 3 of the changed kernel:

| step | predicted | measured |
|---|---|---|
| 1 front | 27.7 | 30.76 |
| 2 to `copy_num(0)` | 8.7 | 10.42 |
| 3 to `turn2(0)` | 6.7 | 7.04 |
| 4 to `copy_num(1)` | 5.0 | 4.81 |
| 5 to the end of `logits(1)` | 13.4 | 13.2 |
| 6 to the last matmul | 23.5 | 24.2 |
| 7 tail | 4.2 | 4.2 |
| span | 89.3 | 94.7 |

**Step 1 failed in the pace of the transfers, and in the path by way of GpSimd.** It had ScalarE wait for `raw[2]` ahead of the second copy of q, and that is what the trace of core 3 shows. `toep` also landed as forecast, at 16.6 for 16.4. But behind it I priced the bytes at 0.32 MB per us one after the other, and they came slower: `ctx_t` landed at 20.3 where my terms give 18.05, `raw[1]` at about 23.2 for 20.5, and `raw[2]` at 29.55 for 26.4 at most. So 2.2 of the 3.2 us were lost before `raw[1]` moved. One price contradicts the row behind it: the 7.1 us from 15.5 to 22.66 on core 6 [rows 6] were given to `ctb`, keys and `raw[0]`, which I priced at 0.8 + 2.4 + 2.4 = 5.6. SyncE issued `raw[2]` only at 18.50; whether that made it later is not shown, as the keys ahead of it landed until 27.3. This is rival A's mechanism, with 30.76 where A has 30.3.

The other path is `raw[1]` by way of GpSimd, which I had as the lower bound: the first root at 22.5 and the gate chain at 25.9. The root ran at 25.33, the transposes behind it at the lower clock, and without the wait for `raw[2]` the chain would have started at about 30.0 (an estimate from 29.28 and the 0.7 us from there to line 729 on core 0). So both paths were late on core 3. On core 2 this one alone sets the front (VectorE waits 4.04 us for the root), and on cores 0 and 7 it is the mixer itself, behind the late `toep`. Run 3 removes both and gives back 5.8 us of front on this core. I also weighed the front against the old slowest core, whose 28.70 held the stall of line 625; against the other cores' 24.0 to 26.3 the same 27.7 would have read as a loss, and I would have asked what the rounding gains there.

**Step 2 failed by the clock.** It had the chain's steps as short as they came (line 743 shorter still) and forgot what the 3.14 us of idle TensorE do. Its terms from 32.0 on add up to 35.7 and not to 36.4, so by them the step is 8.0 us. With 2.4 GHz it takes 8.1 us, on cores 0, 5 and 7 of the changed kernel and on core 3 of run 4. I had priced a fall of the clock in rival B, in the experts' stage, and not in the front, where my own step 1 made TensorE wait. The late `toep` cost clock in the same way on cores 0, 5 and 7, in step 1.

**The hold of GpSimd** (step 2): its effect on single steps came as predicted, and an effect on the time is not to be seen (run 8), where I had 0.6 us.

**Steps 3 to 5** hold within 0.35 us. The third bank, to which steps 5 and 6 gave a part, has 0.1 us (runs 7 and 10).

**Step 6** is 0.7 us short. Of its waits 0.6 us were left where I gave 0.8, so it is the items' own work that I counted too low, 22.7 for 23.6. `down` one item later is worth 1.9 us (run 9); what removed the other waits was not separated.

**Rivals.** B is out: 1.6 us of idle time are left from 52 to 74. C is out: `up` waits for no low part. D is out: line 645 takes 0.18 us on all cores, and run 1 shows that the clears' place does it. The Trainium skill (SBUF — State Buffer, "Who interferes with whom") says that whoever issues first gets the shared pair of ports for the whole instruction; the 2.36 us of [rows 3] spanned the rest of one clear and three whole ones, not two as I wrote (they start at 3.86, 4.11 and 4.31), and went with the clears, so for this kernel the measurement decides. For GpSimd's low parts the same section, by which a VectorE instruction with two inputs in SBUF contends with a GpSimd instruction that reads there, agrees with runs 6 and 12: `corr` from two tiles took 0.66 beside low parts of 0.73 each, and 0.17 without them.

**The median** lies 0.25 under the profiled execution (96.19 for 96.44), so the 1.0 us that I carried over for the spread was not there. Together they hid 1.25 of the 5.4 us by which the span was off. That the time still lies in the range, 0.8 below its upper end, owes something to this luck: the upper end stood for rivals A and B, and A's mechanism came together with a fall of the clock that no rival had in the front.

What stays open: why `toep` takes under 3 us on one core and 6 or 8 on another in the same execution. Run 11 shows that part of it is what stands behind it in the queue; the rest wasn't told apart. Which core is the slowest differs from one execution of the changed kernel to the next (3, 7, 0 and 4 in the four).

## What to carry to other kernels

A copy or rounding that is free by its own length costs a whole transfer when it stands ahead of a critical step in an engine's in-order list: place it behind the steps whose inputs are there, and put the queue of transfers in the order of need. When a change hides a wait of one core, compare its new front with that of the undisturbed cores, or a loss passes as a gain. Where a new order makes TensorE wait, price the matmuls behind the wait at the lower clock too, at the start of the kernel as much as in its dense part.

## What was not expected of the hardware

- TensorE behind 3.14 us without work ran at 0.50 of its clock from 31 to 36 us, fully busy, and 24 matmuls took 5.03 us for 2.84; twelve matmuls of zeros in the gap went with 2.84 us there and on four more cores, while waits of 1.6 to 2.3 us further on kept the scores of three cores at 3.8 to 4.2 (run 4). Ahead of the gap it had worked without a pause (6.00 us of those from 17 to 23).
- The second transfer of `toep`, 256 KB at the same place of the queue, took 3.0 to 6.1 us to land on different cores of the changed kernel, and 8.0 on one core of run 5.
- SyncE spent 2.69 us on issuing four small transfers on core 3 and 3.61 on core 5, against 1.9 on every core of the kernel before.
- One VectorE instruction of 0.18 us can wait 2.36 us beside GpSimd's clears, through more than one of them.
